# Casts of x and v two groups ahead of their products in a low-rank layer kernel

### What is the reference?

```python
# x (128, 64, 256), u = v = fside (128, 1, 256, 16), b = cond (128, 256), W (256, 256)
z1 = jnp.einsum('bfi,bir->bfr', x, v[:, 0]) / inch
z = jnp.einsum('bfr,bor->bfo', z1, u[:, 0]) / r
y = jnp.einsum('bfi,oi->bfo', x, W) + fc_bias + z + b
return x + jax.nn.gelu(y, approximate=False)
```

### Which lines change?

The cast and the rest of x, and those of v, are made two groups ahead of the products in place of one. x(5) and v(5) are split in round 3, and from then on round g splits group g+2. In that round DVE masks and adds first and makes x_lo after it, ahead of the split of z1; ACT has gelu first, then the casts of x and v, then z1, and u of group g+1 at the end. POOL follows. In the last rounds PE makes ranks(LAST) ahead of the whole of main(LAST-1), where it stood between its two halves. Loads are issued six groups ahead. No instruction on a tile is added or removed.

```diff
-LOOKAHEAD = 5
+LOOKAHEAD = 6
@@ sync
             load_bias_rows(2)
+            for g in range(EARLY + 1, LOOKAHEAD):
+                load(g)
@@ gpsimd
-            for g in range(3, LAST - 1):
-                behind_x_lo(g + 1)
-                split_v(g + 1)
-                split_u(g)
-            split_v(LAST)
-            split_u(LAST - 1)
-            split_u(LAST)
+            behind_x_lo(4)
+            split_v(4)
+            split_u(3)
+            behind_x_lo(5)
+            split_v(5)
+            split_u(4)
+            for g in range(4, LAST):
+                if g + 2 < G:
+                    behind_x_lo(g + 2)
+                    split_v(g + 2)
+                split_u(g + 1)
@@ scalar
             split_u(3)
+            split_x(5)
+            split_v(5)
             round_z1(3)
-            for g in range(4, LAST - 1):
-                split_x(g + 1)
-                split_v(g + 1)
+            split_u(4)
+            for g in range(4, LAST):
                 gelu(g - 2)
-                split_u(g)
+                if g + 2 < G:
+                    split_x(g + 2)
+                    split_v(g + 2)
                 round_z1(g)
-            split_x(LAST)
-            split_v(LAST)
-            gelu(LAST - 3)
-            split_u(LAST - 1)
-            round_z1(LAST - 1)
-            split_u(LAST)
+                split_u(g + 1)
             round_z1(LAST)
@@ tensor
             ranks(LAST - 1)
-            wait_py(LAST - 1)
-            main_half(LAST - 1, 0)
             ranks(LAST)
-            main_half(LAST - 1, 1).then_inc(main_done, 1)
+            main(LAST - 1)
             finish(LAST - 2)
```

### What did one profiled run look like?

One profiled execution on the slowest core, in us unless ns is written; L12 is line 12 of the kernel. 1 busy time (PEld: TensorE's weight loads), 2 busy tenths in 40 slices (PEclk: granted clock), 3 DMA queues, 4 the chain that ended last, 5 costly groups with the idle time before them and its releaser, 6 DMA issues.

```text
span 87.7 us, 1452 instructions
## 1 busy us (share of the span) xinstructions
PE 79.6 (91%) x473; PEld 69.0 (79%) x473; DVE 75.7 (86%) x96; ACT 65.4 (75%) x106; POOL 37.4 (43%) x45
## 2 busy tenths in 40 slices
PE   4878999999999799999999999999999996999900
PEld 3446888988898789898989888898989893998900
DVE  3574989999968999999999999999999999969920
ACT  6233899969479897979797979797979797759310
POOL 5446239393610809090807172625344459640000
PEclk9999999999999999999999999999999999999996
DMA  1899999997999498987998898989897524140593
GB/s 25 263 235 297 361 396 340 366 303 301 309 412 286 176 296 330 320 306 282 276 393 295 330 333 341 319 333 273 326 323 308 203 105 161 56 187 7 224 365 132
DMA packets 7544, 23.89 MB, mean 272 GB/s; under 512 B 944, under 2 KB 2224, under 8 KB 7536
## 3 DMA queue, kind: packets, MB, share of 16 engines
q1 hardware_dynamic: 7536, 23.79, 77.2%
HBM read 15.14 MB, written 8.39 MB: 268 GB/s over the span
## 4 chain that ended last, share of the span: by engine, by line
DVE 62%; PE 15%; issue 6%; ACT 5%; DMA 5%; SPq 1%; ACTq 0%; DVEq 0%
DVE raw L375 18%; DVE x_lo L370 17%; DVE pz L385 11%; PE py L488 10%; DVE z_rest L391 10%; DVE z_hl L394 6%; DMA w_raw<-wT 5%; PE pz L479 3%; ACT z_hl L307 1%; ACT x_hi L294 1%; ACT py L314 1%; SPq L150 1%; PE py L533 1%; PE py L528 1%; ACT z_sel L309 1%
## 5 line engine op out<-in xcount | busy, mean ns | idle before, releaser
L229 POOL TENSOR_TENSOR v_hl<-raw,v_hl 128x256 fp32r<-128x256 f32 x16 | 13.6, 850 | 33.2 <-DVE x_lo L370 30.0
L488 PE MATMUL py<-x_hi,w_hi 128*128 128x512 f32 (+1 forms) x68 | 25.2, 385 | 1.5 <-ACT w_hi L269 1.3
L488 PE MATMUL py<-x_lo,w_hi 128*128 128x512 f32 (+1 forms) x68 | 24.9, 381 | 0.0
L488 PE MATMUL py<-x_hi,w_lo 128*128 128x512 f32 (+1 forms) x68 | 24.7, 378 | 0.0
L234 POOL TENSOR_TENSOR u_lo_bias<-raw,u_hi 64x512 fp32r<-64x512 f32 x16 | 20.6, 1290 | 3.1 <-ACT u_hi L301 1.6
L370 DVE TENSOR_TENSOR x_lo<-raw,x_hi 128x1024 fp32r<-128x1024 f32 x14 | 17.2, 1225 | 0.9 <-ACT x_hi L294 0.3
L479 PE MATMUL pz<-x_hi,v_hl 128*128 128x256 f32 x64 | 16.2, 286 | 1.2 <-POOL v_hl L229 1.2
L375 DVE TENSOR_TENSOR raw<-py,raw 128x1024 f32<-128x1024 f32 x14 | 17.0, 1216 | 0.2
L307 ACT CAST z_hl<-pz 64x512 fp32r<-64x512 f32 x16 | 9.3, 581 | 9.8 <-DVE pz L385 9.8
L479 PE MATMUL pz<-x_lo,v_hl 128*128 128x256 f32 x64 | 16.0, 283 | 0.0
L488 PEld LDWEIGHTS py<-x_hi,w_hi 128*128 128x128 f32 x68 | 12.6, 189 | 4.3 <-ACT x_hi L283 1.2
(11 more groups left out here) (36 smaller groups left out, 72.4 us busy)
## 6 DMA issues: line engine op xcount, KB each, us to landing
raw<-packed SPq DMA_DIRECT2D x12, 896.0 KB, 7.0
outT<-raw SPq DMA_DIRECT2D x14, 512.0 KB, 4.3
raw<-packed SPq DMA_DIRECT2D x12, 256.0 KB, 5.3
raw<-packed SPq DMA_DIRECT2D x4, 128.0 KB, 5.1
u_lo_bias<-bias_hl SPq DMA_DIRECT2D x32, 8.0 KB
outT<-raw SPq DMA_DIRECT2D x2, 256.0 KB, 2.9
outT<-raw SPq DMA_DIRECT2D x4, 128.0 KB, 2.4
w_raw<-wT SPq DMA_DIRECT2D x2, 128.0 KB, 3.5
```

Source lines behind the costliest of these rows:

```text
L229: nc.gpsimd.tensor_tensor(v_hl[g % 2][:, :, 1, :], v_of(g).rearrange("p (a r) -> p a r", r=QR), f32(v_hl[g % 2][:, :, 0, :]), ALU.subtract ...
L488: return nc.tensor.matmul(y, w[:, c, o * P:(o + 1) * P], x[g % XBUFS][:, c, cols], start=(c, n) == (0, 0), stop=False, skip_group_check=True)
```

### How fast was the old version?

| what | value |
|---|---|
| time, median of 3 runs | 89.77 us (89.39 to 90.01) |
| time of the profiled execution | 89.47 us |
| its span in the profile | 87.7 us |
| busy: PE, DVE, ACT, POOL | 79.6, 75.7, 65.4, 37.4 us |
| one instruction of DVE: x_lo, add, mask, z_rest, z_hl | 1225, 1216, 697, 684, 692 ns |
| DVE starts x_lo, a round apart | at 45.24 and 49.80 us |
| PE starts the first part of finish, a round apart | at 47.09 and 51.75 us |
| chain that ended last | DVE 62% of the span, PE 15% |
| input of group 4, of group 5: issued | at 12.51, at 15.98 us |
| first cast of group 4, after a wait for its input | at 19.04 us |
| ACT's last work before its z1 cast at 24.75 us: the u_hi cast | at 22.39 us, 0.60 us long |

### What was expected?

PE and DVE were taken as full from about 30 to 72 us, so only idle time at both ends could go. The last half starts about 0.75 us earlier: 89.77 - 0.75 = 89.0 us, range 88.3 to 89.8.

### What happened to the run time?

Change in run time: -0.98%.

The changed kernel takes 88.85 us (median of 15 runs, 88.52 to 90.07), the kernel before 89.77 us beside it (15 runs, 89.39 to 90.03). The ratio is 0.9902, with a 95% interval of 0.9883 to 0.9922: 0.88 us less (0.70 to 1.05). The profiled execution took 88.52 us, and its span is 86.8 us against 87.7 us.

What follows compares the result with a forecast made beforehand.

Steps and rivals of the forecast that it cites:

- 0.65 + 0.27 = 0.92 us in round 3: DVE's only idle time inside the rounds, waiting for ACT; x_lo(5) fills it, and DVE reaches the last mask 0.9 us earlier.
- Steady rounds keep their length: From about 30 to 72 us PE and DVE are full and lose no work: rounds stay 4.66 and about 4.55 us.
- PE's wait of 0.58 us before ranks(5): On PE, the wait before ranks(5), worth 0.58 us over a 4.66 us round, goes.
- PE's wait of 0.76 us before ranks(15): In PE's last rounds it becomes a wait for the split of z1(13), ending near 72.9 us; PE there at 71.7.
- The sum at the end: Last group on PE: first half about 0.5 us earlier, 0.26 us add wait gone, last half and end about 0.75 earlier.
- the slack between the end of the split of z1 and the first matmul that reads it: Between z1 split and finish, the extra x_lo cuts the slack from 1.88 us to about 0.6.
- free for x(5) at 23.0 us: ACT in round 3 is free at 23.0 us; the input of group 5 is expected landed at about 22.5.
- a risk for group 5: Round 3: group 5's input lands two microseconds late, z1 split stalls both engines, about 90.8 us; slower has chance 0.09.

### Why was the prediction right?

Predicted were 89.0 us and a gain of 0.75 us; measured were 88.85 us and, by the ratio of 0.9902, a gain of 0.88 us.

**The main cause of the gain.** VectorE (DVE) was full from round 3 to the last rounds, except for 0.65 + 0.27 = 0.92 us in round 3, in which it waited for ScalarE. The change puts x_lo(5), the making of the rest of x of group 5, into that hole. DVE's order of work also sets when the last rounds go on: before, the last half of the matmuls waited for a DVE add; after, TensorE (PE) waits for DVE's split of z1(13) and runs to the end from there. So the hole comes out at the end. (A second gap of 0.65 us, between the mask and the split of the last group, is there before and after.) The distance on DVE from the mask of group 3 to the mask of group 15, and that from the mask of group 3 to the start of PE's last half, show it free of how the start went. The times of the first two rows are of one set of runs, the others of a second, beside which the kernel before took 89.64 us:

| kernel | mask 3, us | mask 15, us | distance | mask 3 to last half | time |
|---|---|---|---|---|---|
| before | 24.03 | 77.10 | 53.07 | 57.26 | 89.77 us |
| the whole change | 23.86 | 76.16 | 52.30 | 56.60 | 88.85 us, ratio 0.9902 |
| before, with only x(5) and v(5) split early in round 3 | 24.00 | 76.22 | 52.22 | 56.41 | 88.89 us, ratio 0.9938 (0.9893 to 0.9983) |
| the change, with the old order in round 3 alone | 24.58 | 77.90 | 53.32 | 57.61 | 90.17 us, ratio 1.0041 (1.0003 to 1.0079) |
| the change, with the old order of TensorE at the end | 24.60 | 76.90 | 52.30 | 56.48 | 88.93 us, ratio 0.989 (0.985 to 0.9929) |
| the change, with loads five groups ahead | 23.61 | 76.84 | 53.23 | 59.02 | 90.45 us, one execution, partly at a lower clock |

Of the first five, the three kernels that fill the hole have 52.2 to 52.3 us, the two that keep it 53.1 to 53.3. Casts two groups ahead, which is what the change is in name, gain nothing that these runs show: with them, but the hole back, the kernel is no faster than the one before; without them, but the hole filled, the trace is as short as that of the whole change, though the ratio of that kernel is too wide to say so by itself.

**Steady rounds keep their length.** This held. TensorE (PE) was full, 10.00 of 10 us, before and after, in rounds of 4.66 us; DVE's round went from about 4.55 to about 4.56 us (x_lo, the mask, two parts of the split and the add, each within 10 ns of its length before).

**PE's wait of 0.58 us before ranks(5), the matmuls that make z1(5), goes.** It went:

```profile
28.68 0.28 PE L485 MATMUL pz<-x_hi,v_hl 128*128 128x256 f32 x1
```

It had started at 29.34 us. That this is no gain by itself is argued from the traces and not shown by a run, since no run removes this wait without the hole on DVE: in each of the kernels PE stands still again in its last rounds for DVE, or for GpSimd's rest of v, 0.50 to 1.57 us in all where the clock was full.

**PE's wait of 0.76 us before ranks(15) turns into another.** The forecast was that ranks(15), moved ahead of main(14), would wait for the split of z1(13) until about 72.9 us. It started at 72.86 us after a wait of 1.12 us. The move on PE was no part of the gain: with ranks(15) put back between the halves of main(14) the kernel took 88.93 us, ratio 0.989, and the time from the last mask to the last half of the matmuls was 4.18 us in place of 4.30. So the new order costs 0.12 us by the traces, too little for the timed runs to confirm.

**The sum at the end.** The last half of the matmuls was forecast 0.75 us earlier, from a first half 0.5 us earlier and a wait of 0.26 us that goes. It came 81.29 - 80.46 = 0.83 us earlier: the first half of the last group 78.94 - 78.54 = 0.40 us, and the stretch between the two halves was 0.43 us shorter. The last add on DVE came 83.90 - 82.98 = 0.92 us earlier. Some 0.17 us of either is the start (mask of group 3 at 23.86 in place of 24.03), which differs by up to 1.0 us between executions. Without it the last half gained 0.66 us, so that the close agreement of 0.83 with 0.75 is in part luck. On DVE the hole of 0.92 us brought 0.77: round 3 is 0.98 us shorter, the ten rounds behind it are 0.08 us longer together, and the last, from the mask of group 14 to that of group 15, is 0.13 us longer (3.42 in place of 3.29 us). The timed 0.88 us (0.70 to 1.05) is slightly more than the 0.66 us of these two traces; the rest stays open.

**What was off.** First, the slack between the end of the split of z1 and the first matmul that reads it was said to shrink from 1.88 to about 0.6 us. For the same group it was 46.36 - 45.35 = 1.01 us: the prediction took the extra x_lo (1.2 us) off, but did not add that DVE got 0.92 us back while PE moved 0.73 us earlier. At its least, for group 3, it was 27.72 - 27.11 = 0.61 us. Nothing waited. Second, ScalarE was expected to be free for x(5) at 23.0 us and to find its input there. It was free at 22.05 us and waited 0.69 us for the input; DVE was still busy with other work until 24.46 us, so this cost nothing. Third, loads six groups ahead were looked at only as a risk for group 5. In the one profiled execution with loads five ahead, eight of eleven casts of x from group 5 on waited, up to 1.45 us each, and the distance on DVE was 53.23 in place of 52.30 us, so that the hole was back in another form. The casts two groups ahead use their inputs one round sooner, and the earlier loads pay for that; the kernel with only x(5) and v(5) early does without them. What they are worth in time as a rule is open.

The rule of the Trainium skill, Perfetto Trace Analysis, section Optimization Strategy, is to find the gaps on the engine that one optimizes and then what releases them. This case agrees: the gain came from 0.92 us of gap on DVE, which ScalarE's casts released. PE's gap before ranks(15), by contrast, was 1.12, 0.53 and 0 us in three kernels that all have a distance of 52.2 to 52.3 us on DVE.

### What carries over to other kernels?

Where one engine runs its fixed order almost without a pause and the last rounds wait for it, look for the last place where it did pause. Here work moved into that hole shortened the stretch behind it by 0.77 to 0.85 of 0.92 us, and casts further ahead in the rounds behind it added nothing. Compare kernels by the distance between two instructions on that engine, not by their times from the start, when the start varies by as much as the gain. When a stage is moved a round ahead, look whether its loads have to move with it.

### What did the runs show of the hardware?

In the one profiled execution of the changed kernel with loads five groups ahead, PE stood still for 2.06 us before ranks(15), and afterwards its matmuls of 256 columns followed each other every 0.21 us in place of 0.12. The granted clock of the stretches (us, PE, PEld, DVE, ACT, POOL, clock, DMA, GB/s):

```profile
70.00:74.00 4.00, 1.94 (x15) 1.76 (x14) 3.90 (x5) 3.10 (x6) 1.94 (x2) 0.93 0.35 137
73.20:73.40 0.20, 0.00 (x0) 0.00 (x0) 0.18 (x1) 0.00 (x0) 0.20 (x1) 1.00 0.20 72
73.40:73.60 0.20, 0.07 (x1) 0.10 (x1) 0.19 (x1) 0.00 (x0) 0.20 (x1) 0.50 0.05 20
74.00:77.00 3.00, 3.00 (x13) 2.67 (x12) 2.87 (x5) 1.72 (x3) 1.03 (x1) 0.53 0.27 108
77.00:78.00 1.00, 1.00 (x6) 0.82 (x5) 0.54 (x1) 0.43 (x1) 0.25 (x1) 1.00 0.50 201
```

The clock fell to the lower of the two levels, 1.2 in place of 2.4 GHz, at about 73.4 us, while PE stood still. It was 0.53 from 74 to 77 us, which is the lower level for most of the stretch, and 1.00 again from 77 us on, after PE had been busy since 73.53 us. main(14), 12 matmuls, ended and finish(13) began 78.80 - 73.53 = 5.27 us after the start of ranks(15), where the changed kernel took 76.63 - 72.86 = 3.77 us: 1.5 us lost to the clock. The loss reached the end: from the mask of group 15 to the last half it was 82.63 - 76.84 = 5.79 us in place of 4.30. Waits of 1.12 us in the same place in the changed kernel and of 1.57 us in the kernel with casts two groups ahead and DVE's gap put back left the clock at 1.00 from 70 to 77 us. The Trainium skill, TensorE: Matmul & The Clock Gate, section "Part 1: The HAM clock gate", says that the slow clock is the default and that activity releases it. The rows above agree, in one execution: the clock fell in a pause and rose again under load. That the longer wait was the cause is not shown, since one execution of the kernel before had a mean granted clock of 0.575 and took 133.07 us, and why is not on record. But the wait that the new order on PE leaves before ranks(15) is a risk worth knowing: one fall of the clock there cost more than the whole gain of 0.88 us.
